# Preparation of the split factor spread over the 16 steps of a half chunk

### What does this kernel compute?

```python
def _cin(inputs, params):          # inputs: 512 x F0=40 x K=32
    res = inputs
    for wq, wk, wv, cw in params:  # two layers of 200 outputs
        x0_wk = inputs * wk
        x0_wv = inputs * wv
        xi_wq = res * wq
        phi = jnp.einsum('bfk,bgk->bkfg', x0_wk, xi_wq)
        alpha = jax.nn.softmax(phi, axis=2)
        x = alpha * jnp.transpose(x0_wv, (0, 2, 1))[:, :, :, None]
        x = x.reshape(Bb, Kk, -1)
        out = jnp.einsum('bkc,cj->bjk', x, cw[0])
        outs.append(out)
        res = out
    cat = jnp.concatenate(outs, axis=1)
    return cat.sum(axis=-1)
...
h = jnp.concatenate([z, dense_ctx], axis=1)
h = jnp.maximum(h @ W_top1 + b_top1, 0.0)
h = jnp.maximum(h @ W_top2 + b_top2, 0.0)
y = h @ W_top3
```

### What was edited?

All 16 steps of a half are written out, and there is no inner loop any more. The 16 operations of `prepare` are done two each in steps 0 and 1 and one each in steps 2 to 13, where they were two in each of steps 0 to 7. The 48 stores of the split factor go out four or five to a step in steps 6 to 15, where they were twelve to a step in steps 4 to 7. The gathers are three to a step in steps 0 to 13 (the last has one), where they were five to a step in steps 0 to 7. The number of operations, stores and gathers is the same.

```diff
--- before.py
+++ after.py
@@ -81,9 +81,9 @@
 KR = 1
 KPREP = 16
 SEG = STEPS // 2
-PEEL = 8
-A_FROM = PEEL // 2
-A_EACH = A_STORES // (PEEL - A_FROM)
+PREP_OPS = [2, 2, 1, 1, 1, 1, 1, 1, 1, 1, 1, 1, 1, 1, 0, 0]
+A_FROM = 6
+N_GATHER = 3
 KLOGIT = 15
 KPL = 6
 PIECE = 17
@@ -228,12 +228,9 @@
         def pipeline(eng, tick, at_end=None):
 
             def segment(c, h):
-                for s in range(PEEL):
+                for s in range(SEG):
 
                     tick(c, h, SEG * h + s - 3, (s + 1) % 2, s)
-                with eng.Fori(0, (SEG - PEEL) // 2) as it:
-                    tick(c, h, it * 2 + (SEG * h + PEEL - 3), 1)
-                    tick(c, h, it * 2 + (SEG * h + PEEL - 2), 0)
 
             segment(0, 0)
             segment(0, 1)
@@ -316,7 +313,7 @@
                         sp.sem_inc(sp_turn, 1)
                     sp.dma_start(vrow[:, h].rearrange("p (u n) s -> p u (n s)", u=U),
                                  scr_v.rearrange("(u k) (e n) -> (k e) u n", u=U, e=F8)).then_inc(v_in, 16)
-                if part == 4:
+                if part == A_FROM:
                     sp.wait_ge(prep_seq, ready + KSPLIT)
                     sp.sem_inc(sp_turn, 1)
                     if not early(c, h, 2):
@@ -325,7 +322,7 @@
                         sp.sem_inc(sp_turn, 1)
                 if part >= A_FROM:
                     rows = scr_d[SEG * h:SEG * h + SEG].rearrange("s (k x) -> s k x", k=KL)
-                    for i in range(A_EACH * (part - A_FROM), A_EACH * (part - A_FROM + 1)):
+                    for i in range(part - A_FROM, A_STORES, SEG - A_FROM):
                         m, u = divmod(i, U)
                         x = m * WROW + u * BLK * F
                         sp.dma_start(rows[:, :, x:x + F].rearrange("s k f -> k s f"),
@@ -419,7 +416,7 @@
 
             blank_half(0)
             sp.wait_ge(image_out, 16)
-            for part in range(PEEL):
+            for part in range(SEG):
                 store_prepared(0, 0, part)
             blank_half(1)
             sp.wait_ge(image_out, 2 * 16)
@@ -433,7 +430,7 @@
 
             def gather(c, fields):
 
-                if fields[0] == 0:
+                if 0 in fields:
                     pool.dma_start(ids_sb[:], ids[bass.ds(c, 1)].rearrange("o p f -> (o p) f")).then_inc(ids_in, 16)
                     pool.wait_ge(ids_in, c * 16 + 16)
 
@@ -492,8 +489,7 @@
                     pool.wait_ge(split_seq, after(c, d, KPL, 5))
                     nc.gpsimd.tensor_tensor(t_split[:, 4], m_f[:], t_split[:, 3], ALU.subtract).then_inc(split_seq, 1)
                 if part is not None and h == 0:
-                    n_f = F // PEEL
-                    gather(c + 1, range(n_f * part, n_f * part + n_f))
+                    gather(c + 1, range(F)[N_GATHER * part:N_GATHER * part + N_GATHER])
                 if on(c, a):
 
                     if isinstance(a, int):
@@ -526,7 +522,7 @@
 
             def prepare(c, h, part):
 
-                done = [KPREP // PEEL * part]
+                done = [sum(PREP_OPS[:part])]
 
                 def then(ins):
                     done[0] += 1
@@ -570,31 +566,37 @@
                     if not early(c, h, 1):
                         dve.wait_ge(a_out, chunks(c, 2 * 16 * A_STORES, h * 16 * A_STORES))
                     then(nc.vector.tensor_copy(a_split[:, 0], a1_f[:]))
+                if part == 3:
                     prior()
                     then(nc.vector.tensor_tensor(a1_f[:], a1_f[:], a_split[:, 0], ALU.subtract))
-                if part == 3:
+                if part == 4:
                     prior()
                     then(nc.vector.tensor_copy(a_split[:, 1], a1_f[:]))
+                if part == 5:
                     prior()
                     then(nc.vector.tensor_tensor(a_split[:, 2], a1_f[:], a_split[:, 1], ALU.subtract))
-                if part == 4:
+                if part == 6:
                     if not early(c, h, 2):
 
                         dve.wait_ge(x_ready, after(c, SEG * (h - 1), 1, 0))
                     then(nc.vector.tensor_tensor(a_h, by_step, w("a"), ALU.mult))
+                if part == 7:
                     then(nc.vector.tensor_tensor(q_h, by_step, w("q"), ALU.mult))
-                if part == 5:
+                if part == 8:
                     prior()
                     then(nc.vector.tensor_reduce(hi0, a_h, AX.X, ALU.max))
+                if part == 9:
                     then(nc.vector.tensor_reduce(lo0, a_h, AX.X, ALU.min))
-                if part == 6:
+                if part == 10:
 
                     prior()
                     then(nc.vector.tensor_tensor(m_tmp[:], q_h, over_fields(hi0), ALU.mult))
+                if part == 11:
                     then(nc.vector.tensor_tensor(m_h, q_h, over_fields(lo0), ALU.mult))
-                if part == 7:
+                if part == 12:
                     prior()
                     then(nc.vector.tensor_tensor(m_h, m_h, m_tmp[:], ALU.max))
+                if part == 13:
                     then(nc.vector.tensor_tensor(v_h, by_step, w("v"), ALU.mult))
 
             def tick(c, h, t, par, part=None):
```

### What does the profiler show before the change?

The page is one execution under the profiler, slowest core; times in us unless marked ns, Lnnn a source line. Parts: engine busy times, 40 slices in busy tenths (PEclk is TensorE's granted clock), DMA queues, the critical chain, the costliest instruction groups (busy, mean ns, idle before and its releaser), DMA issues. The chain is left out here.

```text
span 3032.3 us, 91851 instructions
## 1 busy us (share of the span) xinstructions
PE 2643.3 (87%) x32220; PEld 1914.8 (63%) x32220; DVE 2122.8 (70%) x1564; ACT 1811.0 (60%) x4246; POOL 1927.3 (64%) x1489
## 2 busy tenths in 40 slices
PE   0489998899889998898889998898889998898499
PEld 0366776676666765576656766676656765675397
DVE  3477897787877887687867887687867886685200
ACT  0266776676656775576657776676656775675100
POOL 5897776567986665567986665567985675562000
PEclk9899999999999999999999999999999999999699
DMA  3556566555555555555555555555555555557680
GB/s 112 123 130 158 154 163 147 140 157 154 143 131 154 155 150 131 148 155 141 135 134 150 158 147 140 146 155 145 135 133 151 154 152 127 147 154 172 147 173 0
DMA packets 860311, 432.41 MB, mean 143 GB/s; under 512 B 574256, under 2 KB 856960, under 8 KB 858673
## 3 DMA queue, kind: packets, MB, share of 16 engines
q1 hardware_dynamic: 853457, 425.20, 54.5%
q0 software_dynamic: 6560, 3.39, 0.8%
HBM read 242.45 MB, written 196.49 MB: 145 GB/s over the span
## 5 line engine op out<-in xcount | busy, mean ns | idle before, releaser
L609 DVE TENSOR_TENSOR ex<-ex,ps_r 128x2000 f32<-128x2000 f32 x512 | 1115.0, 2220 | 346.3 <-ACT ps_r L687 343.0
L667 ACT ACTIVATE ex<-ps_phi 128x400 f32<-128x400 f32 x2560 | 1129.2, 517 | 118.5 <-PE ps_phi L784 117.9
L784 PE MATMUL ps_phi<-t_rows,reused 128*128 128x200 bf16 x5120 | 686.3, 262 | 178.9 <-ACT ex L667 147.8
L784 PEld LDWEIGHTS ps_phi<-t_rows,reused 128*128 128x128 bf16 x5120 | 461.4, 123 | 410.8 <-ACT ex L667 299.4
L847 PE MATMUL ps_o<-reused,xt 128*128 128x200 f32 x3328 | 679.9, 344 | 0.0
L502 POOL TENSOR_TENSOR reused<-reused 128x1600 f32<-128x1600 f32 x128 | 462.6, 3614 | 336.3 <-DVE reused L639 335.9
L795 PE MATMUL ps_z<-ex,zsel 128*32 128x200 f32 x10240 | 671.1, 353 | 0.2 <-ACT ex L667 0.2
L847 PEld LDWEIGHTS ps_o<-reused,xt 128*128 128x128 f32 x3328 | 557.7, 194 | 4.5
L676 ACT COPY xt<-ps_phi 128x384 f32<-128x384 f32 (+2 forms) x512 | 246.6, 482 | 359.4 <-PE ps_phi L837 353.7
L837 PE MATMUL ps_phi<-ident,reused 128*128 128x128 f32 (+1 forms) x1664 | 295.4, 292 | 166.8 <-POOL reused L502 156.7
L813 PE MATMUL ps_s<-ex,vst 128*32 128x200 f32 x8192 | 407.0, 340 | 28.5 <-DVE ex L609 25.9
(11 more groups left out here) (71 smaller groups left out, 1774.1 us busy)
## 6 DMA issues: line engine op xcount, KB each, us to landing
scr_r<-rz SPq DMA_DIRECT2D x128, 800.0 KB
r_rows<-scr_r SPq DMA_DIRECT2D x256, 400.0 KB, 3.3
t_rows<-scr_t SPq DMA_DIRECT2D x128, 400.0 KB
reused<-scr_d SPq DMA_DIRECT2D x512, 80.0 KB
scr_t<-t_split SPq DMA_DIRECT2D x256, 150.0 KB
scr_s<-s_st SPq DMA_DIRECT2D x512, 25.1 KB
scr_t<-t_split SPq DMA_DIRECT2D x128, 100.0 KB
scr_d<-in_blank SPq DMA_DIRECT2D x2, 5140.0 KB, 20.4
```

The costliest lines, as they stand in the source:

```text
L609: nc.vector.tensor_tensor(e, e, ps_r[qh][:, 0:2 * G].unsqueeze(1).to_broadcast([P, FG, 2 * G]), ALU.mult).then_inc(norm_done, 1)
L667: nc.scalar.activation(ex[par][:, j, 2 * qh:2 * qh + 2, :].rearrange("p q g -> p (q g)"), slot("p", p)[:, 0:2 * G], ACT.Exp).then_inc(ex_r ...
L784: mm = nc.tensor.matmul(slot("p", p)[:, i * G:i * G + G], a_diag[par][:, q * KH + kh, fg:KL * F:FG], t_rows[par][:, q * KH + kh, :], start ...
```

### How long did it take before?

| what | before |
|---|---|
| median of 3 runs (lowest, highest) | 3032.08 us (3027.05, 3038.84) |
| the profiled execution's own time | 3034.05 us |
| its span | 3032.3 us |
| PE busy | 2643.3 us (87%) |
| VectorE (DVE) busy | 2122.8 us (70%) |
| GpSimd (POOL) busy | 1927.3 us (64%) |
| ScalarE (ACT) busy | 1811.0 us (60%) |
| mean granted clock of TensorE | 0.956 |
| ACT `ps_r` waiting for the transfer of `r_rows` | 186.1 us in 40 waits, longest 29.2 |

### Faster or slower?

The edit saved 3.5% of the run time.

The kernel after takes 2924.36 us (median of 4 runs, 2921.2 to 2928.66), beside 3029.57 us for the kernel before on the same chip: a ratio of 0.9651, 95% interval 0.9621 to 0.9682. That is 105 us less, and 6 us under the forecast of 2930.

What follows compares the result with a forecast made beforehand. The prediction took the order of SyncE's queue, not an engine, to bound the kernel where the change acts. From 3032 us it took 80 for the stores and 22 for gathers and VectorE work: 2930 us, range 2860 to 3000.

Steps and rivals of the forecast that it cites:

- the order of the queue bounds the store steps: SyncE's queue: twelve stores issue for 7.24 us ahead of rz, so r_rows comes late; store steps take 25.4 us against 19.0.
- the stores' part: Store steps: four paying 6.4 us each become ten paying about 1.6; 10 us less in each of eight halves, 80 us.
- 1.4 us of that is free: SyncE's queue in a store step: of 3.0 us issuing five stores, 1.4 us fits in the wait for rz.
- the loop costs nothing: Inner loop: its own cost and the longer code count as nothing; written-out steps without stores go as fast as the loop's.
- The gathers and operations: GpSimd and VectorE: gathers from five to three save 2.2 us a step; with less VectorE work, 20 to 25 us.
- The way to the other side: SyncE's queue: no real slack, five issues cost 3.3 us in ten steps, ending at 3070 us; slower had chance 0.05.

### Why the total was right and its parts were not

**The main cause.** (A step handles 4 samples, and 16 steps are a half.) The change took 105 us off, and no single part of it carries half of that. Built up one part at a time, the ratio to the kernel before went from 1 to 0.9907 (all steps written out), 0.9812 (gathers three to a step), 0.9777 (VectorE's operations one or two to a step) and 0.9651 (stores four or five to a step): with the kernel before at 3035 us, 28, 29, 11 and 38 us. Each of these is uncertain by some 10 us, so that the 11 cannot be told from nothing, and the order matters, since the parts overlap: with the gathers still five to a step, dealing out the stores was worth 21 us, not 38. The largest part, the stores, works through the order of SyncE's queue, the one queue that issues every transfer of a step: a step's stores were issued ahead of the transfer of `rz`, and ScalarE then waited for `r_rows`, which is `rz` read back, 20.7 us in four store steps before, and 12.7 us in nine after. A part of the gain comes through TensorE's clock, which the prediction does not mention: the mean granted clock rose from 0.956 to 0.985, and as it has only two levels, that is an estimated 270 us of the time at the lower one before and 90 us after. It was lowest in the steps behind stores, in which TensorE stood still the longest (0.90 over four of them); what the clock gave back by itself, no run separates.

**That the order of the queue bounds the store steps: right.** With the twelve stores of the kernel before moved behind the transfer of `rz`, and nothing else, it took 2979.24 us in place of 3036.43, and with the four or five stores of the changed kernel moved so, 2837.16 us (0.9332 of the kernel before). The stores and the steps that they belong to were the same, so the traffic of the burst is not what the regained time was lost to. The Trainium skill's page "DMA: Bandwidth & Descriptors", section "Rules for kernel authors", says that spreading transfers over issuing engines gives no bandwidth, as all share the same 16 DMA engines, and only saves issue time; the trace agrees that issue time is a cost by itself, 6.45 us for twelve stores with the DMA engines only 54% busy. Issuing the stores from another engine was not tried.

**The size of the stores' part: twice too large.** The prediction counted 80 us, from 6.4 us lost in each of four steps against 1.6 us in each of ten, and the runs say 38. The failing step is "1.4 us of that is free": the time that the queue has to spare ahead of `rz` was read in a step without stores and taken off the issue of five stores. As a reading it was typical: in the last six steps of a half of the kernel before, which are steps of the loop and lie well behind the stores, the queue was through 1.4 us before `rz` was ready, on average (chunks 1 to 3). It did not carry over. With the steps written out and nothing else changed, the same six steps had 0.1 us to spare; and in the changed kernel the queue sent `rz` out 3.3 us after it was ready behind five stores, whose issue takes 2.6 us, and 0.3 us where none stood ahead of it. Where the spare time went was not traced. The steps themselves grew by less than that delay. With operations and gathers dealt out but stores twelve to a step, the four steps behind stores took 24.8 us each, 5.9 above an undisturbed 18.9 (23 us in a half); with all dealt out ten took about 20.9, 2.0 above it (20 us in a half). That is 3 to 4 us in a half, where 10 were forecast; times eight some 30 us. The stores' total issue time does not fall by dealing them out (five take 2.61 us on average, twelve take 6.45, 0.52 and 0.54 us each). A store step grows by 0.5 to 1 us less than its issue takes, and this is won in six more steps.

**That the loop costs nothing: wrong.** Writing it out, with all the rest as it was, brought 28 us (3010.25 us). The comparison behind it, written-out steps without stores at 18.5 us and the loop's at 18.6 to 18.9, did hold: written out, steps 11 to 15 of a half take 18.4 to 20.1 us, no less than in the loop (18.5 to 19.1). The gain lies in other steps. One place is seen: in the first two loop steps of the first halves, right behind the stores, SyncE's queue sent `rz` out 2.3 and 2.0 us after it was ready, and written out 0.1 us and at once; the steps after them fell from 20.2 and 20.8 us to 18.7 and 18.5, some 15 us over four chunks. The second halves gained as much as the first (333.7 to 329.6 us), mostly in steps 3, 4 and 8, and why is open. The loop over the chunks, which is still there, shows what a jump back can do: TensorE stood still at it with nothing that the profile shows to wait for (timeline of TensorE in the kernel before):

```profile
1388.75 0.86 PE L795 MATMUL ps_z<-ex,zsel 128*32 128x200 f32 x16
1392.82 1.11 PE L837 MATMUL ps_phi<-ident,reused 128*128 128x128 f32 x4 [3.21 <-issue]
1393.72 0.54 PE L784 MATMUL ps_phi<-t_rows,reused 128*128 128x200 bf16 x2
1396.22 0.53 PE L784 MATMUL ps_phi<-t_rows,reused 128*128 128x200 bf16 x2 [1.96 <-issue]
```

The Trainium skill's page "Runtime: NRT & Kernel Launch", section "Instruction fetch mechanics", says that a taken branch to code outside a small window of fetched instructions stalls the engine, and that this is a reason to write code out. The 3.21 and 1.96 us at one jump back of the chunk loop agree with it, and 3.47 us at the other. For the inner loop TensorE shows nothing of the kind: apart from these two places its trace has no such hole above 0.2 us in the pipelined steps. The longer code itself cost nothing visible: instruction traffic rose from 3.82 to 5.78 MB, while the shortest steps stayed at 18.4 to 18.5 us.

**The gathers and operations: right in kind, too small.** 20 to 25 us were forecast, and the two together are worth 40 (29 and 11). The saving of 2.2 us of GpSimd a step was about right (2.5 us with the pauses between gathers in the filling of the pipeline, 1.6 us by the means over the whole trace, 5.4 for five and 3.8 for three). What was missed is how often GpSimd was the slowest. In the filling of the pipeline this is shown: with five gathers its round, the work for one step, was 19.7 us, with three 17.2, and the filling alone became 7 us shorter (first `rz` at 143.09 us, before at 150.27). For the steps of the first halves that had gathers it is inferred from a round of 19.7 us against 18.4 to 18.6 for an undisturbed step, and from their becoming shorter when only the gathers were dealt out.

**The way to the other side did not come.** It priced five issues at 3.3 us in each of ten steps, where the prediction's own 0.60 us a store gives 3.0 and the steps grew by 2.0 us. Its premise, that a disturbed step has no slack on the queue, came nearer to what the trace shows (`rz` sent out 3.3 us late) than the 1.4 us of the forecast. With 28 us from the loop and 40 from the rest, even its price would not have made the kernel slower. So the forecast of 2930 was hit by luck: a gain of the stores that was 42 us too large stood against a loop at 28 us too little and gathers and operations at some 18 us too little.

### What carries over to other kernels?

Where one in-order queue sets the length of a step, dealing its background transfers over more steps wins only a part of what they cost (38 us here), since their total issue time stays; putting them where the queue waits for another transfer to land wins most of what they cost, as long as they fit (here 97 us more, for the same transfers: store steps fell from 20.9 to 19.4 or 19.5 us, with 18.9 undisturbed). Do not take slack read in an undisturbed step for slack in a loaded one: here 1.4 us was read, and it was not there. When several kinds of background work share the same steps, ask which engine each of them fills: two costs that hide one another have to be moved together, and neither shows its worth alone.

### What did the runs show of the hardware that was not expected?

- Issuing a small store took longer right behind the 800 KB transfer of `rz` than ahead of it: twelve took 8.34 us against 6.45, five took 3.98 us against 2.61 (means). It accounts for most of what the moved stores of the kernel before fell short of their expectation; with the five stores of the changed kernel, which held `r_rows` back by 0.45 us, for a part. What the issue waits for, the traces do not show.
- The granted clock of TensorE was 0.90 over four steps of 25.4 us in which its matmuls filled 83.61 of 101.42 us, and 1.00 over nine steps of 20.6 us in which they filled 172.23 of 185.09 us. In the first stretch it stood still for 4.5 us a step and part of the time was spent at the lower level (1.2 GHz); in the second, at 1.4 us a step, all of it at the upper (2.4 GHz).
- A gather of one column, with its pause, takes 1.25 us of GpSimd where nothing disturbs it (0.95 and 0.30), and the longest took 5.6 us; dealt over more steps the mean rose from 1086 to 1278 ns.
